# A third score buffer and one copied bank for the weighted sums in a fused attention and output kernel on eight cores

## The chip, the cores and the metric

The kernel runs on the 8 cores of one Trainium2 chip, one launch. The metric is the device time of the slowest core in microseconds. The work is split by rows of the sequence, and each core has its own inputs and outputs; the cores exchange nothing.

## The reference

One layer on x of 8192 x 4096 (f32): attention with a norm ahead of it, then a small mixture of adapters.

```python
xn = layernorm(x)                        # no weights
q = (xn @ wq).reshape(1, 8192, 32, 128)  # 32 query heads
k, v = xn @ wk, xn @ wv                  # one key and value head, 128 wide
scores = einsum('bqhd,bkd->bhqk', q, k) / sqrt(128), causal
x = x + (softmax(scores) @ v).reshape(1, 8192, 4096) @ wo
xn = layernorm(x)
base = xn @ W_base.T + b_base            # 4096 x 4096
w = top-2 softmax weights over 8 experts of xn @ W_router.T
lora = sum over e of w[e] * 2 * (xn @ lora_A[e].T) @ lora_B[e].T   # rank 16
x = x + base + lora
```

## The kernel before

Each core owns 1024 of the 8192 rows: every eighth unit of 16 rows, so that all cores have the same causal work. The stages are:

1. Own rows: norm, transpose on TensorE, queries (line 483), and beside them the keys and values of the first 8 of 16 groups of 512 rows. VectorE and ScalarE make the statistics of these early groups.
2. Attention. An **entry** e (64 of them, `NENT`) is one unit of 16 own rows with all 32 heads, 512 columns. It has key tiles 0 to e of 128 rows, taken two at a time: a **batch**, 1056 in all (`NBATCH`). For batch b TensorE makes the scores (lines 563 and, with a mask, 566), ScalarE the exponentials into the ring `uring` of 8 slots (line 756), TensorE the weighted sum of values (`weighted`, line 577). VectorE adds exponentials for the softmax's denominator: `add_quad` (line 950) two batches at a time, `end_sum` (lines 967 to 982) folds them into one of 4 `red` buffers. Their sum over rows is a product with ones (`denominators`, line 588). `invert` (lines 990, 992) transposes it and takes reciprocals; `normalise` (lines 998, 1002) spreads them and multiplies the weighted sum.
3. Output projection and adapters: 128 units of 32 products (line 647), with residual, second norm and router between them.

The order in stage 2 is written out by hand as **ticks**, one per batch. At tick b TensorE issues scores of b, the weighted sum of b-2, denominators that are due, and a piece of late work; the other engines go by the same ticks. `sum_ticks` (line 112) sets when sums, denominators and normalisations are due. `late_part` (lines 508, 759, 1007) places the keys and values of the late groups 8 to 15: one **window** of `WINDOW` = 112 ticks each, the first from tick `WINDOW_0` = 24. In a window o counts ticks. VectorE squares an eighth of the inputs at o = 1, 5, ... 29 (line 883); TensorE makes their column sums in a burst of 8 narrow products at o = 5, 9, ... 33 (lines 411, 413); small steps follow; 32 key products at o = 46 to 69 (line 531) and 32 value products at o = 75 to 98 (line 541), each 4 in 3 ticks.

In PSUM there are two score buffers `big` of two banks (`b % 2`), two banks for weighted sums in turn by entry, one for denominators, one for the late work (`kvb`). Scores of b wait for exponential b-2. The first weighted sum of an entry e waits for the normalisation of entry e-2. All queues are in order, so what stands behind a waiting instruction on its engine waits too. POOL issues the loads: late weights, then the input quarters (`load_late`, line 1151), then the output weights after the last late value product. `after_attention` (line 368) holds back the residual and further loads of stage 3 until the last normalisation.

## Time and profile before

| what | us |
| --- | --- |
| the three runs shown | 2882.19, 3317.63, 3319.87 (median 3317.63) |
| the profiled execution | 2875.18 |
| its slowest core, first to last instruction (the span) | 2873.6 |
| its other cores | 2862.0 to 2872.0 |

The profile is of one execution, on its slowest core. Engines are PE (TensorE), DVE (VectorE), ACT (ScalarE), POOL (GpSimd) and SP (SyncE); PEld is TensorE's weight load. Times are from the span's start. "Idle before" is the engine's idle time just ahead of a group of instructions, with what released it. Durations of matmuls overlap, so their pace is read from their starts. A stretch's row has the busy time of each engine in it, with the number of instructions in brackets.

### The profile page before, as it was taken

The page shows a single profiled execution, that of the slowest core. Times are in us where ns is not written, and L with a number is a line of the kernel's source. Part 1 is how long each engine was busy: PE and PEld are TensorE (multiplying, and loading weights), DVE is VectorE, ACT ScalarE, POOL GpSimd, SP SyncE. Part 2 cuts the span into 40 slices and gives each one's busy share as a digit, 9 for nine tenths or more (in the row PEclk, how much of TensorE's full clock was granted, in tenths as well). Part 3 has the DMA queues.
Part 4 walks back from the last instruction along what each step waited for, and adds up shares of the span by engine and source line. Part 5 has one row for each costly group of instructions (what it writes and reads, how often), then busy time and mean ns, then how long its engine had stood idle before and what let it go on. Part 6 is the DMA issues. An engine that isn't in the chain of part 4 may idle for free.

```text
span 2873.6 us, 41756 instructions; the slowest of 8 cores (2862.0 to 2873.6 us)
## 1 busy us (share of the span) xinstructions
PE 2711.4 (94%) x12894; PEld 1185.9 (41%) x13151; DVE 1509.6 (53%) x2148; ACT 1445.6 (50%) x1578; POOL 126.9 (4%) x245
## 2 busy tenths in 40 slices
PE   3999999997999999999999999999999998999999
PEld 2444444442333333434343433334444454544444
DVE  6676667746776767676766666651221242312121
ACT  6433333425888998999998989970000022100000
POOL 0000000000000000000000001000010000011000
PEclk8999999999999999999999999999999999999999
DMA  9977666556030302113030204219777779389832
GB/s 264 147 117 121 126 113 119 110 94 103 1 59 1 59 14 47 27 34 49 11 59 1 45 1 72 47 33 192 169 151 160 159 184 220 111 151 186 179 93 70
DMA packets 77028, 280.03 MB, mean 97 GB/s; under 512 B 8720, under 2 KB 9104, under 8 KB 62864
## 3 DMA queue, kind: packets, MB, share of 16 engines
q0 software_dynamic: 33616, 176.24, 36.6%
q1 hardware_dynamic: 38592, 84.33, 10.1%
q10 hardware_dynamic: 4608, 16.78, 2.0%
q8 instruction: 115, 1.88, 0.3%
q14 instruction: 97, 0.79, 0.1%
HBM read 417.89 MB, written 33.55 MB: 157 GB/s over the span
## 4 chain that ended last, share of the span: by engine, by line
PE 66%; ACT 15%; DVE 7%; DMA 6%; issue 5%; ACTq 1%; DVEq 0%; SPq 0%; another core or an unknown queue 0%; POOL 0%; POOLq 0%
PE big L647 28%; ACT uring L756 13%; PE big L483 13%; PE big L563 8%; PE bank L577 7%; DVE kwork L950 2%; DMA qr<-xown 2%; PE bank L462 2%; DMA xres<-xown 2%; PE big L460 2%; DMA xres<-x2scr 1%; PE bank L531 1%; DMA wq<-wqh 1%; PE bank L541 1%; PE big L566 1%
## 5 line engine op out<-in xcount | busy, mean ns | idle before, releaser
L756 ACT ACTIVATE uring<-big,shift 128x1024 bf16<-128x1024 f32 (+1 forms) x1056 | 1112.3, 1100 | 134.0 <-PE big L563 78.0
L563 PE MATMUL big<-qr,KV 128*128 128x512 bf16 x2020 | 618.6, 379 | 45.3 <-ACT uring L756 34.2
L577 PE MATMUL bank<-uring,KV 128*128 128x512 bf16 x2040 | 612.4, 379 | 8.7 <-DVE qr L1002 5.2
L647 PE MATMUL big<-xnT,qr 128*128 128x512 bf16 x2755 | 614.6, 380 | 3.3
L483 PE MATMUL big<-xnT,wq 128*128 128x512 bf16 x2003 | 455.3, 382 | 13.7 <-DVE xnT L853 6.3
L647 PEld LDWEIGHTS big<-xnT,qr 128*128 128x128 bf16 x2816 | 275.4, 98 | 329.8 <-issue 3.5
L1109 DVE TENSOR_TENSOR xsum<-big,xres 128x512 f32<-128x512 f32 x128 | 88.5, 692 | 544.4 <-PE big L654 186.4
L563 PEld LDWEIGHTS big<-qr,KV 128*128 128x128 bf16 x2080 | 171.5, 97 | 396.9 <-issue 304.4
L950 DVE TENSOR_TENSOR kwork<-kwork,uring 128x2048 bf16<-128x2048 bf16 x204 | 249.3, 1222 | 113.0 <-ACT uring L756 110.1
L577 PEld LDWEIGHTS bank<-uring,KV 128*128 128x128 bf16 x2080 | 201.7, 97 | 254.5 <-issue 11.6
L483 PEld LDWEIGHTS big<-xnT,wq 128*128 128x128 bf16 x2048 | 200.7, 99 | 254.2 <-issue 23.4
L647 PE MATMUL big<-KV,qr 128*128 128x512 bf16 x1251 | 279.6, 380 | 1.4
L950 DVE TENSOR_TENSOR kwork<-uring 128x2048 bf16<-128x2048 bf16 x144 | 176.3, 1224 | 194.6 <-ACT uring L756 194.0
L877 DVE TENSOR_TENSOR masks<-masks,kwork 128x512 f32<-128x512 f32 x240 | 166.3, 693 | 112.3 <-ACT kwork L696 112.3
L788 ACT ACTIVATE lnvn<-mvn,epst 128x1 f32<-128x1 f32 x8 | 2.4, 296 | 376.6 <-DVE negmu L1120 376.1
L647 PEld LDWEIGHTS big<-KV,qr 128*128 128x128 bf16 x1280 | 125.3, 98 | 150.8 <-issue 1.6
L696 ACT ACTIVATE kwork<-qr 128x512 f32<-128x512 bf16 x128 | 80.6, 629 | 132.1 <-DVE masks L877 93.8
L696 ACT ACTIVATE kwork<-xe 128x512 f32<-128x512 bf16 x128 | 80.7, 630 | 100.6 <-DVE masks L877 100.6
L967 DVE TENSOR_TENSOR kwork<-kwork 128x1024 bf16<-128x1024 bf16 x144 | 99.8, 693 | 30.4 <-DVE kwork L950 21.9
L686 ACT CAST qr<-big 128x512 bf16<-128x512 f32 x64 | 37.0, 579 | 103.6 <-PE big L483 103.6
L870 DVE TENSOR_TENSOR kwork<-kwork,xe 128x512 f32<-128x512 f32 x128 | 87.6, 684 | 0.0
L541 PE MATMUL bank<-xnT 128*128 128x512 bf16 x255 | 86.2, 379 | 0.1
(131 smaller groups left out, 1777.6 us busy)
## 6 DMA issues: line engine op xcount, KB each, us to landing
wq<-wqh POOLq DMA_DIRECT2D x32, 1024.0 KB, 11.6
xnT<-xt POOLq DMA_DIRECT2D x32, 1024.0 KB, 8.6
xnT<-woh POOLq DMA_DIRECT2D x48, 512.0 KB, 23.1
xnT<-wbh POOLq DMA_DIRECT2D x40, 512.0 KB, 25.7
qr<-xown SPq DMA_DIRECT2D x8, 2048.0 KB, 21.9
qr<-xt POOLq DMA_DIRECT2D x16, 1024.0 KB, 9.8
xe<-xt POOLq DMA_DIRECT2D x16, 1024.0 KB, 10.4
xres<-xown SPq DMA_DIRECT2D x64, 256.0 KB, 8.2
```

The costliest lines, as they stand in the source:

```text
L483: ins = t.matmul(qps[hid % 2], wq[ot % 2][:, c * 128:(c + 1) * 128], xnT[:, c * 1024 + hh * 512:c * 1024 + (hh + 1) * 512], start=(c == 0) ...
L541: ins = t.matmul(kvb, wkv_late(c, 1), xl[jq % NL][:, (c % 8) * 512:(c % 8 + 1) * 512], start=(c == 0), stop=(c == NCHUNK - 1))
L563: ins = t.matmul(to, key_tile(j), qr[:, 4096 + e * 512:4096 + (e + 1) * 512], start=True, stop=not masks)
L577: ins = t.matmul(ppv[e % 2], value_tile(j), u_t(b, 1, i), start=(j == 0), stop=(j == e))
L647: ins = t.matmul(yps[n % NB], raw3[:, tt, c * 128:(c + 1) * 128], ws[s % 3][:, c * 512:(c + 1) * 512], start=(c == 0), stop=(c == 31 and s ...
L696: s.activation(sqf, xe[j % 2][:, r * 512:(r + 1) * 512], AF.Square, bias=0.0, scale=1.0).then_inc(a_sqf, 1)
L756: s.activation(u_t(b, len(tiles)), big[b % 2][:, 0:n], AF.Exp, bias=shift[:], scale=SCALE).then_inc(a_exp, 1)
L870: v.tensor_tensor(kA if last else accx, accx, x, OP.add).then_inc(d_ax, 1)
L877: v.tensor_tensor(kC if last else accs, accs, sqf, OP.add).then_inc(d_as, 1)
L950: v.tensor_tensor(tsum, x, u_t(first + 2 * i, 4), OP.add).then_inc(d_red, 1)
L967: v.tensor_tensor(half, x[:, 0:1024], x[:, 1024:2048], OP.add).then_inc(d_t, 1)
L1109: v.tensor_tensor(xsum[n % 2][:], yps[n % NB], xres[n % 2][:], OP.add).then_inc(d_y, 1)
```

## The change

It moves the borders of PSUM and the order of stage 2.

- PSUM: three score buffers `big`, one bank `ppv` for weighted sums, one for late work. The denominators have no bank of their own: those of an entry, made together by one call, take the first half of the next score buffer in turn. `buffer_uses` deals the buffers out in the order of use, and `free_buffer` waits for what held it: an exponential, or the transpose of denominators.
- VectorE copies the finished weighted sum to `praw` in SBUF (`copy_weighted`), and `normalise` reads it there. The next entry's first weighted sum waits for this copy (`d_pv`) and stands two ticks behind it (`weighted_ticks`).
- The last entry's denominators come behind the first unit of stage 3.
- A window has 117 ticks and starts at tick 12. One key or value product stands in a tick; statistics bursts come 3 ticks behind their squares; VectorE's late work comes first in its tick, ahead of normalisations and additions.
- The first two late input quarters are loaded ahead of the late weights.
- In stage 1 the same products go to other banks.

```diff
@@ -118,16 +118,12 @@
         if not is_end(n):
             add.append(first + 2 * i + 1)
             continue
-        slack = 5 if e >= 12 else 3
-        a = max(last_batch(k), den[k - NRED] if k >= NRED else 0)
+        a = max(last_batch(k), den[SUMS[k - NRED][0]] if k >= NRED else 0)
         add.append(a)
-        d = max(a + slack, den[-1] + 1 if k else 0)
-        if k == SUMS_BY[e] and e >= 1:
-            d = max(d, inv[e - 1][0] + (3 if e >= 12 else 1))
-        den.append(d)
         if k == SUMS_BY[e + 1] - 1:
+            d = max(a + (5 if e >= 12 else 3), den[-1] + 1 if e else 0)
+            den.append(d)
             inv.append((d, d + 1) if e >= 12 else (d, d))
-            assert e + 2 >= NENT or inv[e][1] <= FIRST_BATCH[e + 2] + 1
...
 ADD_TICK, DEN_TICK, INV_TICK = sum_ticks()
-
-
-WINDOW = 112
-WINDOW_0 = 24
+def weighted_ticks():
+
+
+    pv, copy = [], []
+    for b, (e, tiles) in enumerate(BATCHES):
+        t = b + 2
+        if b == FIRST_BATCH[e] and e >= 1:
+            t = max(t, copy[e - 1] + 2)
+        pv.append(max(t, pv[-1] if b else 0))
+        if b + 1 == FIRST_BATCH[e + 1]:
+            copy.append(max(pv[b], INV_TICK[e - 1][1] if e else 0))
+    assert all(pv[b] <= b + NU - 2 for b in range(NBATCH))
+    return pv, copy
+
+
+PV_TICK, COPY_TICK = weighted_ticks()
+LAST_TICK = max(PV_TICK[-1], INV_TICK[-1][1], COPY_TICK[-1])
+
+
...
+def buffer_uses():
+
+
+    uses = []
+    for tick in range(LAST_TICK + 1):
+        if tick < NBATCH:
+            uses.append(("scores", tick))
+        uses += [("den", e) for e in range(NENT - 1) if DEN_TICK[e] == tick]
+    buf = {u: n % NBUF for n, u in enumerate(uses)}
+    before = {u: uses[n - NBUF] for n, u in enumerate(uses) if n >= NBUF}
+    buf["den", NENT - 1] = 2
+    before["den", NENT - 1] = [u for u in uses if buf[u] == 2][-1]
+    return buf, before
+
+
+BUF, BEFORE = buffer_uses()
...
+WINDOW = 117
+WINDOW_0 = 12
+
+
+SQUARES_AT = {1 + 4 * part: part for part in range(8)}
+STAT_AT = {4 + 4 * part: part for part in range(8)}
+STAT_COPY_AT, MEAN_AT, MEAN_COPY_AT, MEAN_SQUARE_AT, VARIANCE_AT = 33, 35, 36, 38, 40
+KEY_AT = {43 + c: c for c in range(NCHUNK)}
+INVERSE_AT, SCALED_MEAN_AT, KEYS_AT = 44, 47, 75
+VALUE_AT = {77 + c: c for c in range(NCHUNK)}
+VALUES_AT, TRANSPOSES_AT, VALUE_COPY_AT = 109, 112, 113
+
+
+def late_tick(tick):
+    return NEARLY + (tick - WINDOW_0) // WINDOW, (tick - WINDOW_0) % WINDOW
...
+        praw = right(p3, "praw", [128, 512], F32)
...
-        big = [held.enter_context(nc.psum_tensor(f"big{i}", [128, 1024], F32)) for i in range(2)]
-        bank = [held.enter_context(nc.psum_tensor(f"bank{i}", [128, 512], F32)) for i in range(4)]
+        big = [held.enter_context(nc.psum_tensor(f"big{i}", [128, 1024], F32)) for i in range(3)]
+        bank = [held.enter_context(nc.psum_tensor(f"bank{i}", [128, 512], F32)) for i in range(2)]
         qps = [big[0][:, 0:512], big[0][:, 512:1024]]
         kps = [big[1][:, 0:512], big[1][:, 512:1024]]
-        vps = [bank[0][:], bank[1][:]]
-        ppv = vps
-        den = bank[2][:]
-        kvb = bank[3][:]
-        ptx = [p[:].bitcast(BF16) for p in bank]
+        vps = [big[2][:, 0:512], big[2][:, 512:1024]]
+        ppv = bank[0][:]
+        esb = bank[0][:]
+        kvb = bank[1][:]
+        ptx = [p.bitcast(BF16) for p in (vps[0], vps[1], bank[0][:], bank[1][:])]
         yps = [big[0][:, 0:512], big[0][:, 512:1024], big[1][:, 0:512], big[1][:, 512:1024]]
...
                 def late_part(tick):
-
-                    g, o = NEARLY + (tick - WINDOW_0) // WINDOW, (tick - WINDOW_0) % WINDOW
+                    g, o = late_tick(tick)
                     if not NEARLY <= g < NGROUP:
                         return
-                    if 5 <= o < 37 and (o - 5) % 4 == 0:
-                        part = (o - 5) // 4
+                    if o in STAT_AT:
+                        part = STAT_AT[o]
                         jq = 4 * (g - NEARLY) + part // 2
...
+                def free_buffer(what, n):
+                    old = BEFORE.get((what, n))
+                    if old is None:
+                        return
+                    if old[0] == "scores":
+                        t.wait_ge(a_exp, old[1] + 1)
+                    else:
+                        t.wait_ge(d_rec, old[1] + 1)
                 def scores(b):
                     e, tiles = BATCHES[b]
@@ -552,13 +608,14 @@
                         t.wait_ge(c_mask, 32)
...
-                    if b >= 2:
-                        t.wait_ge(a_exp, b - 1)
-                    if b == FIRST_BATCH[e] and e % 4 == 0:
+                    if b == 2:
+                        t.wait_ge(d_v, NEARLY)
+                    free_buffer("scores", b)
+                    if e % 4 == 0 and e in tiles:
                         t.wait_ge(d_k, e // 4 + 1)
                         t.wait_ge(a_vt, e // 4 + 1)
                     for i, j in enumerate(tiles):
-                        to = big[b % 2][:, i * 512:(i + 1) * 512]
+                        to = big[BUF["scores", b]][:, i * 512:(i + 1) * 512]
                         masks = [m for m, on in ((padneg, j == 0), (diagneg, j == e)) if on]
                         ins = t.matmul(to, key_tile(j), qr[:, 4096 + e * 512:4096 + (e + 1) * 512],
                                        start=True, stop=not masks)
...
                 def weighted(b):
                     e, tiles = BATCHES[b]
                     t.wait_ge(a_exp, b + 1)
-                    if b == FIRST_BATCH[e] and e >= 2:
-                        t.wait_ge(d_raw, e - 1)
+                    if b == FIRST_BATCH[e] and e >= 1:
+                        t.wait_ge(d_pv, e)
                     if b == 0:
                         t.wait_ge(d_v, NEARLY)
                     for i, j in enumerate(tiles):
-                        ins = t.matmul(ppv[e % 2], value_tile(j), u_t(b, 1, i),
+                        ins = t.matmul(ppv, value_tile(j), u_t(b, 1, i),
                                        start=(j == 0), stop=(j == e))
                     ins.then_inc(p_pv, 1)
-                def denominators(k):
-                    e = SUMS[k][0]
-                    t.wait_ge(d_red, END_STEP[k] + 1)
-                    if k == SUMS_BY[e] and e >= 1:
-                        t.wait_ge(d_rec, e)
-                    if k == 0:
-                        t.wait_ge(d_var, NEARLY)
-                    t.matmul(den, ones[:], red[k % NRED][:], start=(k == SUMS_BY[e]),
-                             stop=(k == SUMS_BY[e + 1] - 1)).then_inc(p_den, 1)
-
-                done = 0
-                for b in range(NBATCH + 4):
+                def denominators(e):
+                    t.wait_ge(d_red, END_STEP[SUMS_BY[e + 1] - 1] + 1)
+                    free_buffer("den", e)
+                    for k in range(SUMS_BY[e], SUMS_BY[e + 1]):
+                        ins = t.matmul(big[BUF["den", e]][:, 0:512], ones[:], red[k % NRED][:],
+                                       start=(k == SUMS_BY[e]), stop=(k == SUMS_BY[e + 1] - 1))
+                    ins.then_inc(p_den, 1)
+
+                weighed, done = 0, 0
+                for b in range(LAST_TICK + 1):
                     if b < NBATCH:
                         scores(b)
-                    if 2 <= b < NBATCH + 2:
-                        weighted(b - 2)
-                    while done < len(SUMS) and DEN_TICK[done] <= b:
+                    while weighed < NBATCH and PV_TICK[weighed] <= b:
+                        weighted(weighed)
+                        weighed += 1
+                    while done < NENT - 1 and DEN_TICK[done] <= b:
                         denominators(done)
                         done += 1
                     if b < NBATCH:
                         late_part(b)
-                while done < len(SUMS):
-                    denominators(done)
-                    done += 1
+                assert weighed == NBATCH and done == NENT - 1
...
                 t.wait_ge(a_exp, NBATCH)
                 for n, (s, tt) in enumerate(UNITS):
+                    if n == 1:
+                        denominators(NENT - 1)
...
                         v.wait_ge(d_red, n)
                     if k >= NRED:
-                        v.wait_ge(p_den, k - NRED + 1)
+                        v.wait_ge(p_den, SUMS[k - NRED][0] + 1)
...
-                def invert(e):
-                    v.wait_ge(p_den, SUMS_BY[e + 1])
+                def copy_weighted(e):
+                    v.wait_ge(p_pv, FIRST_BATCH[e + 1])
                     if e >= 1:
                         v.wait_ge(d_raw, e)
-                    v.transpose(sinv[:], den).then_inc(d_rec, 1)
+                    v.tensor_copy(praw[:], ppv).then_inc(d_pv, 1)
+
+                def invert(e):
+                    v.wait_ge(p_den, e + 1)
+                    if e >= 1:
+                        v.wait_ge(d_raw, e)
+                    v.transpose(sinv[:], big[BUF["den", e]][:, 0:512]).then_inc(d_rec, 1)
                     v.wait_ge(d_rec, e + 1)
                     v.reciprocal(inv16[:].unsqueeze(2),
                                  sinv[:].rearrange("p (b j) -> p b j", b=16)[:, :, 0:1]).then_inc(d_ri, 1)
@@ -998,49 +1060,55 @@
                     v.transpose(sinv[:].rearrange("p (b j) -> p b j", b=16),
                                 inv16[:].unsqueeze(2).to_broadcast([128, 16, 32])).then_inc(d_rb, 1)
                     v.wait_ge(d_rb, e + 1)
-                    v.wait_ge(p_pv, FIRST_BATCH[e + 1])
+                    v.wait_ge(d_pv, e + 1)
                     v.tensor_tensor(raw3[:, tt, :].rearrange("p (h k r) -> p h k r", h=32, k=8)[:, :, k8, :],
-                                    ppv[e % 2].rearrange("p (h r) -> p h r", h=32),
+                                    praw[:].rearrange("p (h r) -> p h r", h=32),
                                     sinv[:].rearrange("p (h r) -> p h r", h=32),
                                     OP.mult).then_inc(d_raw, 1)
...
-                steps_done, inverted, normalised = 0, 0, 0
-                for b in range(INV_TICK[-1][1] + 1):
+                steps_done, inverted, normalised, copied = 0, 0, 0, 0
+                for b in range(LAST_TICK + 1):
+                    if b < NBATCH:
+                        late_part(b)
                     while normalised < NENT and INV_TICK[normalised][0] <= b:
                         if inverted == normalised:
                             invert(inverted)
                             inverted += 1
                         if INV_TICK[normalised][1] > b:
                             break
+                        if copied == normalised:
+                            copy_weighted(copied)
+                            copied += 1
                         normalise(normalised)
                         normalised += 1
+                    while copied < NENT and COPY_TICK[copied] <= b:
+                        copy_weighted(copied)
+                        copied += 1
                     while steps_done < len(STEPS) and ADD_TICK[steps_done] <= b:
                         if is_end(steps_done):
                             end_sum(steps_done)
                         else:
                             add_quad(steps_done)
                         steps_done += 1
-                    if b < NBATCH:
...
                 g.wait_ge(p_q, 64)
+                load_late(0)
+                load_late(1)
                 g.dma_start(xnT[:, 24576:32768], wkvh).then_inc(c_wkvl, 16)
-                for jq in range(4 * (NGROUP - NEARLY)):
+                for jq in range(2, 4 * (NGROUP - NEARLY)):
                     load_late(jq)
                 g.wait_ge(p_vq, 4 * (NGROUP - NEARLY))
```

TensorE at the border of two entries, before, in a key stretch (L563 scores, L577 weighted sums, L531 key products, L588 denominators; the number is that of the buffer or bank):

```order
L563 MATMUL big1<-qr,KV 128x512 x2
L577 MATMUL bank0<-uring,KV 128x512
L531 MATMUL bank3<-xnT 128x512 x2
L563 MATMUL big0<-qr,KV 128x512 x2
L577 MATMUL bank1<-uring,KV 128x512 x2
L531 MATMUL bank3<-xnT 128x512
L563 MATMUL big1<-qr,KV 128x512 x2
L577 MATMUL bank1<-uring,KV 128x512 x2
L531 MATMUL bank3<-xnT 128x512
L563 MATMUL big0<-qr,KV 128x512 x2
L577 MATMUL bank1<-uring,KV 128x512 x2
```

And after, in a value stretch (L620 scores, L634 weighted sums, L588 value products, L642 denominators):

```order
L620 MATMUL big1<-qr,KV 128x512 x2
L634 MATMUL bank0<-uring,KV 128x512 x2
L588 MATMUL bank1<-xnT 128x512
L620 MATMUL big2<-qr,KV 128x512 x2
L588 MATMUL bank1<-xnT 128x512
L620 MATMUL big0<-qr,KV 128x512 x2
L634 MATMUL bank0<-uring,KV 128x512 x4
L588 MATMUL bank1<-xnT 128x512
L620 MATMUL big1<-qr,KV 128x512 x2
L634 MATMUL bank0<-uring,KV 128x512 x2
L642 MATMUL big2<-red3,ones 128x512
L642 MATMUL big2<-red0,ones 128x512
```

Before, the weighted sums of the next entry go on in the other bank. After, one tick has none, the next has four products, and the denominators of the entry stand together in a score buffer a tick later.

VectorE at the end of an entry, before (L967 to L977 end of a sum, L950 additions, L990 to L1002 normalisation, here out of bank1):

```order
L967 TENSOR_TENSOR kwork<-kwork 128x1024
L971 TENSOR_TENSOR kwork<-kwork,uring 128x1024
L977 TENSOR_TENSOR red0<-kwork 128x512
L950 TENSOR_TENSOR kwork<-uring 128x2048
L990 STREAM_TRANSPOSE sinv<-bank2 128x512
L992 RECIPROCAL inv16<-sinv 128x16
L998 STREAM_TRANSPOSE sinv<-inv16 128x512
L1002 TENSOR_TENSOR qr<-bank1,sinv 128x32x16
```

And after (L1006 additions, L1023 to L1033 end of a sum, L1046 the copy, L1052 to L1064 normalisation):

```order
L1006 TENSOR_TENSOR kwork<-kwork,uring 128x2048 x2
L1023 TENSOR_TENSOR kwork<-kwork 128x1024
L1027 TENSOR_TENSOR kwork<-kwork,uring 128x1024
L1033 TENSOR_TENSOR red0<-kwork 128x512
L1046 COPY praw<-bank0 128x512
L1006 TENSOR_TENSOR kwork<-uring 128x2048
L1052 STREAM_TRANSPOSE sinv<-big2 128x512
L1054 RECIPROCAL inv16<-sinv 128x16
L1060 STREAM_TRANSPOSE sinv<-inv16 128x512
L1064 TENSOR_TENSOR qr<-praw,sinv 128x32x16
```

The copy is one instruction more, between the end of an entry's sums and the first addition of the next. The normalisation reads the copy, and its transpose a score buffer.

## Rows read from the trace of the kernel before

**Rows 1.** The page: busy time, a row of the 40 slices, the last chain.

```profile
PE 2711.4 (94%) x12894; PEld 1185.9 (41%) x13151; DVE 1509.6 (53%) x2148; ACT 1445.6 (50%) x1578; POOL 126.9 (4%) x245
...
ACT  6433333425888998999998989970000022100000
...
PE 66%; ACT 15%; DVE 7%; DMA 6%; issue 5%; ACTq 1%; DVEq 0%; SPq 0%; another core or an unknown queue 0%; POOL 0%; POOLq 0%
```

**Rows 2.** All instructions of line 756: duration ns min/median/max, first and last start.

```profile
L756 ACT ACTIVATE uring<-big,shift x1056: 678/1114/1138, 655.8 to 1918.3; 128x1024 bf16<-128x1024 f32 x165, 128x512 bf16<-128x512 f32 x11
```

**Rows 3.** Busy us of each engine by stretch; clock, DMA share, GB/s last.

```profile
655.80:695.50 39.70, 27.38 (x108) 10.00 (x108) 27.92 (x50) 23.93 (x24) 1.75 (x4) 0.96 1.00 165
695.50:744.50 49.00, 42.12 (x221) 15.35 (x226) 42.99 (x58) 38.80 (x40) 0.00 (x0) 1.00 0.08 17
...
833.80:974.00 140.20, 128.70 (x598) 51.43 (x608) 98.24 (x127) 120.73 (x118) 2.12 (x4) 0.99 0.18 31
974.00:1108.90 134.90, 127.16 (x595) 50.65 (x605) 94.16 (x115) 120.67 (x118) 2.12 (x4) 1.00 0.18 32
...
1243.10:1375.70 132.60, 126.51 (x593) 50.34 (x603) 89.68 (x110) 120.68 (x118) 2.12 (x4) 1.00 0.19 33
...
1776.50:1919.50 143.00, 137.74 (x554) 46.48 (x564) 90.05 (x103) 140.58 (x137) 0.00 (x0) 1.00 0.27 46
```

**Rows 4.** The same for parts of window 4: statistics, key products, value products.

```profile
1243.10:1289.00 45.90, 42.28 (x221) 15.09 (x225) 33.72 (x40) 40.28 (x40) 0.00 (x0) 1.00 0.01 1
...
1298.20:1327.80 29.60, 28.69 (x132) 12.68 (x132) 17.42 (x21) 26.78 (x27) 0.00 (x0) 1.00 0.00 1
...
1333.00:1361.70 28.70, 28.59 (x132) 12.86 (x132) 17.16 (x21) 26.21 (x26) 1.72 (x4) 1.00 0.65 104
```

**Rows 5.** Timeline behind the windows: start us, us, engine, line, operation.

```profile
1899.54 18.64 ACT L756 ACTIVATE uring<-big,shift 128x1024 bf16<-128x1024 f32 x18
...
1901.80 0.59 PE L563 MATMUL big<-qr,KV 128*128 128x512 bf16 x2
...
1902.23 0.59 PE L577 MATMUL bank<-uring,KV 128*128 128x512 bf16 x2
```

**Rows 6.** Timeline, a statistics burst with what stands ahead and behind it.

```profile
1252.78 0.38 PE L577 MATMUL bank<-uring,KV 128*128 128x512 bf16 x1
...
1253.09 0.39 PE L411 MATMUL bank<-xnT,ones 128*32 128x512 bf16 x1
...
1253.86 0.38 PE L563 MATMUL big<-qr,KV 128*128 128x512 bf16 x1 [0.16 <-issue]
```

**Rows 7.** Who waited for whom in 1243 to 1289 us: total, times, longest.

```profile
ACT uring L756 <- PE big L563: 3.3, 6, 1.1
PE big L563 <- ACT uring L756: 2.3, 9, 0.6
```

**Rows 8.** VectorE groups by line and shape: busy us, mean ns | idle before.

```profile
L883 DVE TENSOR_TENSOR xnT<-xnT 128x2048 bf16<-128x2048 bf16 x64 | 78.0, 1219 | 0.1
...
L967 DVE TENSOR_TENSOR kwork<-kwork 128x1024 bf16<-128x1024 bf16 x144 | 99.8, 693 | 30.4 <-DVE kwork L950 21.9 <-ACT uring L756 8.6
...
L977 DVE TENSOR_TENSOR red<-kwork 128x512 bf16<-128x512 bf16 x118 | 50.2, 426 | 12.3
...
L990 DVE STREAM_TRANSPOSE sinv<-bank 128x512 f32<-128x512 f32 x64 | 45.4, 710 | 6.7 <-PE bank L588 6.7
L1002 DVE TENSOR_TENSOR qr<-bank,sinv 128x512 bf16<-128x512 f32 x64 | 44.3, 692 | 11.1 <-DVE sinv L998 9.0 <-PE bank L577 2.1
```

**Rows 9.** Line 875, an f32 copy within SBUF: duration ns min/median/max.

```profile
L875 DVE COPY masks<-kwork x8: 420/420/475, 97.1 to 562.5; 128x512 f32<-128x512 f32 x8
```

**Rows 10.** Waits of the whole span: total us, times, longest.

```profile
POOL xnT L1161 <- PE bank L541: 139.1, 1, 139.1
...
PE bank L411 <- DVE xnT L883: 14.9, 14, 2.5
```

**Rows 11.** Timeline at the end of the attention stage.

```profile
1922.38 0.59 PE L588 MATMUL bank<-red,ones 128*128 128x512 bf16 x1 [2.20 <-DVE red L977]
...
1922.76 3.47 PE L647 MATMUL big<-xnT,qr 128*128 128x512 bf16 x9
```

60 lines of the change are left out of this document (29 added, 31 removed).

## The prediction

> **What bounds the kernel now.** I read the page first: TensorE is busy for 94% of 2873.6 us, and in the 40 slices ScalarE is at 8 or 9 tenths for a long time only in the middle [rows 1]. That is the attention stage, the only one in which the change moves much. It runs from the first exponential at 655.8 us to the last at 1918.3 us: 1262.5 us for 1056 batches ("ticks") [rows 2]. The chain that ended last lies for 66% on TensorE and for 15% on ScalarE [rows 1]: the path changes hands in this stage.
>
> Next the busy time by stretch [rows 3]. From tick 24 on there are eight windows of 112 ticks, in each of which one group of late keys and values is made beside the attention. Windows 2 to 7 run from 974.0 to 1776.5 us: 133.8 us each, 1.19 us a tick (window 1 140.2, window 4 132.6). Behind them 137 exponentials take 143.0 us, 1.043 us a tick. ScalarE alone could go at 18.64 / 18 = 1.036 us a tick [rows 5], so the tail is bound by ScalarE and the windows are not.
>
> What bounds a window is seen in its parts, taken for window 4 [rows 4]. A matmul costs 0.216 us when they follow one another: a tick's two for scores start at 1901.80, its two weighted sums at 1902.23 [rows 5], so a tick without late work is 4 x 0.216 = 0.862 us of TensorE. In the key stretch (24 ticks, 32 more products) TensorE has 20.7 + 6.9 us, and 1.1 for the 5 matmuls of denominators and masks that stand there, 28.7 us, and it took 29.6; the value stretch took 28.7. There TensorE is the bound. In the statistics stretch (37 ticks) eight bursts cost 0.65 us each: the last product starts at 1252.78, the burst at 1253.09, the next scores at 1253.86, 1.08 us, of which 0.216 are the product's own and some 0.2 aren't there in every burst [rows 6]. TensorE has 31.9 + 5.2 + 9 x 0.216 = 39.0 us there, ScalarE 38.3, VectorE 33.7 busy, and it took 45.9. No engine is full: about 7 us a window go to engines that wait for each other. The waits name them: ScalarE for scores, TensorE for an exponential [rows 7]. With two score buffers the scores of tick b wait for exponential b-2, so a burst on TensorE starves ScalarE and then the reverse.
>
> **The change part by part.**
> *Third score buffer.* Scores of tick b wait for exponential b-3. It removes the mutual wait where buffers have room: at most 7 us in each of eight windows, 56 us; in the key and value stretches nearly nothing, since TensorE is full.
>
> *Late ticks.* A window becomes 117 ticks, the first starts at tick 12, and one key or value product stands in each of 64 ticks instead of 4 in 3. The tail shrinks from 137 to 108 ticks. By the same prices, a window's parts are: statistics, 33 ticks, 28.5 + 5.2 + 8 x 0.216 = 35.4 us (TensorE); 10 ticks of ScalarE with its copies, logarithm and exponential, 12.9; two product stretches of 32 ticks, 27.6 + 6.9 + 1.4 = 35.9, with the 0.9 and 0.0 by which the old ones exceeded their sums scaled up, 73.0 together; 2 and 8 ticks of ScalarE, 2.1 and 8.9. Together 132.3 us for 117 ticks, if nothing waits.
>
> *VectorE.* It gains one copy of 128x512 f32 out of the bank per entry, 64 in all. The trace has no such copy. The nearest rows are the f32 product that reads the bank, 0.69 us, and an f32 copy between SBUF tiles, 0.42 us [rows 9]. I take 0.69, the row that reads the same memory; the whole is 27 to 44 us on VectorE. The other end is below nothing for the path: a bank is free sooner. In the K and V stretches VectorE is busy for 17 of 29 us [rows 4], and that idle time hides it. In the statistics stretch it is not hidden well: 33.7 us busy in 37 ticks, of which squares 8 x 1.22 = 9.8 [rows 8]; the rest scaled to 33 ticks is 21.3, the copies of 1.6 entries 1.1: 32.2 us, with some 40 gaps of 0.06 about 34.7 against TensorE's 35.4. Two engines both full don't meet perfectly: I add 3 us a window, between 0 (perfect) and 7 (as now). So 135.3 us a window.
> The trace prices the copy. The Trainium skill ("VectorE: DVE Perf Modes", section "The perf-mode tier table") says that an f32 operand in PSUM runs at the plain rate, which would point to the 0.69 end; the same page's "Rules for kernel authors" advises copying out of PSUM first only where many operations follow. Here one follows, so by that rule the copy is pure cost, as in the rival "VectorE takes over" below.
>
> *The first entries.* They are short, so the chain per entry (transpose 0.71, a short reciprocal, transpose 0.71, product 0.69) [rows 8] fills VectorE: in the first 61 ticks, 88.7 us, it is busy for 27.9 + 43.0 = 70.9 us [rows 3]. Both kernels do their first eight squares in these 61 ticks. 13 copies add 9.0 us: 79.9 us, and with some 120 gaps of 0.06 about 87. I take 94 us, that is 5 more than now; the ends are 80 (the third buffer pays here too) and 100 (copies and squares fully in line). The products of the remaining 68 ticks of this window cost 132.3 - 35.4 - 12.9 - 6.8 = 77.2 us.
>
> *One bank for the weighted sums.* New wait: the first weighted sum of an entry waits for the copy. It stands two ticks behind it, and its tick holds four products after a tick with none. Queued behind it on TensorE are all later scores, and for those ScalarE waits. VectorE sums up the entry's end (0.69 + 0.43 us [rows 8], up to 2.3), then copies 0.69, so the copy lands 2.2 to 3.6 us after the entry's last exponential; TensorE, which waits there for the third exponential of the next entry at the least, comes to the product three ticks of 1.13 us, 3.4 us, after it. So nothing on most entries; up to 1 us, if squares stand ahead too. It is inside the 3 us.
>
> *Denominators in a lent buffer.* The number of matmuls is the same (151). For three ticks after them two buffers are left, as now; scores three ticks later wait for VectorE's transpose, some 2 us away. Cost 0 to 0.7 us per entry, and I take 0, covered by the slack of a tick.
>
> *Ends.* The last denominator goes behind the first product unit, so TensorE no longer stands 2.20 us for it [rows 11]: -2.2. The residual loads start some 5 us later, VectorE's first sum too; TensorE needs it only before its fifth unit, 27 us on. The output weights are loaded once the late values are done: 149 ticks before the end now, POOL having waited 139.1 us for it [rows 10], 117 after. Loading takes some 40 us (DMA share 0.27 of the tail's 143 us [rows 3]), so nothing. In the head the first two input quarters go ahead of the weights in POOL's queue, which is right for squares at tick 13; nothing.
>
> **Sum.** 94 + 77.2 + 7 x 135.3 + 108 x 1.043 = 1230.9 us from first to last exponential, against 1262.5: -31.6; with the end -33.8. The profiled execution took 2875.18 us, of which 2873.6 is the span, so 2841. That execution lies 0.2% below the lowest of the three runs (2882.19); the median shown, 3317.63, is 15% above it and not of the same kind, so nothing here is scaled to it.
>
> **The rivals.**
> 1. *The third buffer pays in full.* No 3 us a window and the head at 80: 94 becomes 80 and 7 x 3 goes, -35 more, so 2806; with TensorE's full stretches averaged against ScalarE's some 10 less. For it: no engine's own work fills 90% of the statistics stretch now, and TensorE's wait for squares is 14.9 us in all [rows 10]. Against: VectorE then has less than 1 us to spare there.
> 2. *VectorE takes over* (the other side). The copy stands behind an addition of 1.22 us or squares of 1.22 us at most entries, so TensorE stands at its first weighted sum, and cannot go on to scores. It decides once the copy lands later than 3.4 us after the entry's last exponential. One such instruction ahead costs about 1 us at 63 entries, 63 us, less the 34 gained: 2904, slower by 1%; with both ahead 2960. For it: statistics stretches and the head. Against: product stretches, half the ticks, leave VectorE 40% idle.
> 3. *The wait only moves.* The two-buffer ticks after each denominator, 3 of some 16, and the wait for their transpose keep the old coupling, 7 us a window; then 7 x 4 more: 2869, no change.
>
> **How the numbers follow.** A measurement of this kernel tells about 2% (57 us) from no change. Forecast (2825 to 2870): 0.46. Rival 1: 0.27, nearly all of it faster by over 2%. Rival 2: 0.14, half of it slower by over 2%. Rival 3: 0.13. Faster by over 2% 0.28, within 2% 0.64, slower 0.08. Range 2797 to 2893: it takes in rival 1 to its floor and the mild half of rival 2.
>
> **What would show it.** In the profile after: windows of 117 ticks at 134 to 138 us; statistics stretch at 38 us for 33 ticks; the first 61 ticks not shorter than now; VectorE busy some 40 us more in all, copies at 0.69 us; the stage ended by some 108 ticks at 1.04 us; TensorE with little wait on the new copy. Wrong if TensorE waits over 20 us for the copy in all, if the head is 10 us shorter, or if a window takes under 132 or over 140 us.

## The result and the profile after

The change did not make the kernel faster: 2884.28 us (median of 18 runs, 2880.2 to 3112.74) against 2879.41 (median of 18, 2873.03 to 3319.87), ratio 1.0023 with an interval of 1.0015 to 1.0031. The forecast was 2841. The profiled execution took 2884.53 us; the span of its slowest core, core 5, is 2882.7. The runs far above the median are disturbed ones (a lower TensorE clock on all cores of a die), and no ratio here rests on them.

The page after, with the same rows as [rows 1]:

```profile
PE 2704.6 (94%) x13151; PEld 1202.6 (42%) x13151; DVE 1550.3 (54%) x2212; ACT 1434.3 (50%) x1578; POOL 126.6 (4%) x245
...
ACT  6433334425888898989898999960000032100000
...
PE 59%; DVE 13%; ACT 11%; DMA 9%; issue 6%; DVEq 1%; ACTq 0%; SPq 0%; POOL 0%; POOLq 0%
```

In the chain that ended last VectorE has 13% where it had 7%, and TensorE 59% where it had 66%: more of the path lies on VectorE. The exponentials, as in [rows 2]:

```profile
L812 ACT ACTIVATE uring<-big,shift x1056: 678/1114/1329, 653.6 to 1918.4; 128x1024 bf16<-128x1024 f32 x165, 128x512 bf16<-128x512 f32 x11
```

First to last is 1264.8 us, against 1262.5 before and 1230.9 in the sum. Busy time by stretch, for [rows 3]: the first 61 ticks in two parts, the rest of window 0, windows 1, 2 and 4, the tail:

```profile
653.60:675.10 21.50, 15.48 (x55) 5.49 (x54) 16.80 (x31) 11.58 (x13) 1.71 (x4) 0.84 0.99 155
675.10:752.10 77.00, 61.84 (x290) 23.12 (x289) 65.04 (x96) 52.95 (x53) 0.00 (x0) 0.93 0.30 53
752.10:837.80 85.70, 78.24 (x353) 33.94 (x350) 63.25 (x88) 71.67 (x70) 2.12 (x4) 0.98 0.27 50
837.80:985.00 147.20, 131.66 (x633) 55.41 (x632) 107.71 (x141) 125.09 (x124) 2.11 (x4) 0.99 0.15 29
985.00:1120.20 135.20, 128.28 (x624) 53.65 (x622) 101.33 (x126) 124.72 (x124) 2.11 (x4) 1.00 0.17 32
...
1259.20:1395.40 136.20, 128.80 (x625) 53.67 (x623) 97.30 (x117) 124.50 (x124) 2.11 (x4) 1.00 0.17 32
...
1806.10:1919.50 113.40, 108.11 (x445) 37.01 (x443) 72.85 (x85) 108.50 (x109) 0.00 (x0) 1.00 0.41 67
```

The tail is as long as was forecast (112.3 us from its first exponential to the last, 112.6 forecast). The head is 98.5 us (94 forecast), the rest of window 0 85.7 (77.2), window 1 147.2 (135.3), windows 2 to 7 135.2 to 139.0. In window 4, for [rows 4]:

```profile
1259.20:1300.00 40.80, 36.24 (x205) 13.34 (x204) 34.24 (x40) 34.11 (x35) 0.00 (x0) 1.00 0.00 1
1311.00:1348.30 37.30, 35.67 (x164) 15.78 (x165) 24.62 (x31) 35.00 (x36) 0.00 (x0) 1.00 0.00 1
1351.20:1387.10 35.90, 35.35 (x165) 15.90 (x163) 23.46 (x30) 33.83 (x33) 1.86 (x4) 1.00 0.47 89
```

The statistics part takes 40.8 us (38 forecast) and has 4.6 us outside TensorE's busy time (3.6 before). The waits say for whom, from 653 to 1919 us and, below them, before the change:

```profile
ACT uring L812 <- PE big L620: 124.9, 163, 3.9
PE bank L634 <- DVE praw L1046: 61.8, 58, 2.7
DVE sinv L1052 <- PE big L642: 29.8, 39, 3.4
...
PE big L620 <- ACT uring L812: 1.0, 2, 0.6
```

```profile
ACT uring L756 <- PE big L563: 78.0, 181, 3.3
...
PE big L563 <- ACT uring L756: 34.2, 120, 0.8
```

The third buffer did what it is for: ahead of scores TensorE waits 1.0 us in all for an exponential, where it waited 34.2, and 2.1 more ahead of denominators. In place of that stand 61.8 us at 58 of 63 entries, for the copy. ScalarE pays too: its wait for scores grew from 78.0 to 124.9 us. One of them, at the end of entry 40 (weight loads left out; line 588 is value products, 620 scores, 634 weighted sums, 1006 `add_quad`, 1023 to 1038 `end_sum`, 1046 the copy):

```profile
1213.64 1.22 DVE L1006 TENSOR_TENSOR kwork<-kwork,uring 128x2048 bf16<-128x2048 bf16 x1
...
1214.95 0.38 PE L634 MATMUL bank<-uring,KV 128*128 128x512 bf16 x1
...
1215.03 0.69 DVE L1023 TENSOR_TENSOR kwork<-kwork 128x1024 bf16<-128x1024 bf16 x1 [0.17 <-DVE kwork L1006]
...
1215.83 0.43 DVE L1035 TENSOR_TENSOR red<-kwork 128x512 bf16<-128x512 bf16 x1
1216.03 0.59 PE L620 MATMUL big<-qr,KV 128*128 128x512 bf16 x2
1216.36 0.42 DVE L1038 TENSOR_TENSOR red<-red,uring 128x512 bf16<-128x512 bf16 x1
1216.70 0.68 DVE L1046 COPY praw<-bank 128x512 f32<-128x512 f32 x1
1217.53 1.02 PE L634 MATMUL bank<-uring,KV 128*128 128x512 bf16 x4 [0.90 <-DVE praw L1046]
```

Entry 40's last exponential ends at 1213.53. The bank has its last value at 1215.33 (1214.95 + 0.38). The copy could start there, but it stands in VectorE's queue behind three instructions of `end_sum` and starts at 1216.70. TensorE is through with its scores at 1216.62, stands for 0.90 us, and starts the next entry's weighted sums at 1217.53, 0.15 us behind the copy's end at 1217.38.

### The profile page after: what moved, and what is told of

It reads as the page before. It is cut to its first block, busy times and chain, and to the rows that moved or that the text cites. A ratio compares the mean times of both kernels' runs of the same rounds, so it can differ in the third digit from the quotient of the medians.

```text
span 2882.7 us, 42118 instructions; the slowest of 8 cores (2861.7 to 2882.7 us)
## 1 busy us (share of the span) xinstructions
PE 2704.6 (94%) x13151; PEld 1202.6 (42%) x13151; DVE 1550.3 (54%) x2212; ACT 1434.3 (50%) x1578; POOL 126.6 (4%) x245
## 4 chain that ended last, share of the span: by engine, by line
PE 59%; DVE 13%; ACT 11%; DMA 9%; issue 6%; DVEq 1%; ACTq 0%; SPq 0%; POOL 0%; POOLq 0%
PE big L703 25%; PE big L533 12%; ACT uring L812 9%; PE bank L634 8%; PE big L620 6%; DMA xres<-xown 4%; DVE kwork L1006 3%; DMA x2q<-x2scr 2%; DMA qr<-xown 2%; DVE kwork L1023 2%; DMA wq<-wqh 2%; PE big L510 1%; PE big L512 1%; DVE praw L1046 1%; PE big L642 1%
## 5 line engine op out<-in xcount | busy, mean ns | idle before, releaser
L812 ACT ACTIVATE uring<-big,shift 128x1024 bf16<-128x1024 f32 (+1 forms) x1056 | 1101.5, 1114 | 147.5 <-PE big L620 124.9
L634 PE MATMUL bank<-uring,KV 128*128 128x512 bf16 x2080 | 617.1, 382 | 67.4 <-DVE praw L1046 61.8
L620 PE MATMUL big<-qr,KV 128*128 128x512 bf16 x2080 | 633.6, 381 | 5.2 <-PE bank L463 2.8
L634 PEld LDWEIGHTS bank<-uring,KV 128*128 128x128 bf16 x2080 | 189.2, 98 | 360.5 <-issue 187.2
L620 PEld LDWEIGHTS big<-qr,KV 128*128 128x128 bf16 x2080 | 198.5, 98 | 270.4 <-issue 53.3
L1006 DVE TENSOR_TENSOR kwork<-kwork,uring 128x2048 bf16<-128x2048 bf16 x204 | 249.4, 1223 | 96.4 <-ACT uring L812 94.9
L1006 DVE TENSOR_TENSOR kwork<-uring 128x2048 bf16<-128x2048 bf16 x144 | 176.3, 1225 | 149.9 <-ACT uring L812 148.6
L1023 DVE TENSOR_TENSOR kwork<-kwork 128x1024 bf16<-128x1024 bf16 x144 | 99.7, 693 | 28.8 <-DVE kwork L1006 22.5
L588 PE MATMUL bank<-xnT 128*128 128x512 bf16 x256 | 97.0, 379 | 3.9 <-DVE kwork L955 3.9
L579 PE MATMUL bank<-xnT 128*128 128x512 bf16 x256 | 97.8, 382 | 0.5 <-DVE kwork L946 0.4
```

The source lines that it names most:

```text
L579: ins = t.matmul(kvb, wkv_late(c, 0), xl[jq % NL][:, (c % 8) * 512:(c % 8 + 1) * 512], start=(c == 0), stop=(c == NCHUNK - 1))
L588: ins = t.matmul(kvb, wkv_late(c, 1), xl[jq % NL][:, (c % 8) * 512:(c % 8 + 1) * 512], start=(c == 0), stop=(c == NCHUNK - 1))
L620: ins = t.matmul(to, key_tile(j), qr[:, 4096 + e * 512:4096 + (e + 1) * 512], start=True, stop=not masks)
L634: ins = t.matmul(ppv, value_tile(j), u_t(b, 1, i), start=(j == 0), stop=(j == e))
L812: s.activation(u_t(b, len(tiles)), big[BUF["scores", b]][:, 0:n], AF.Exp, bias=shift[:], scale=SCALE).then_inc(a_exp, 1)
L1006: v.tensor_tensor(tsum, x, u_t(first + 2 * i, 4), OP.add).then_inc(d_red, 1)
```

## The experiments

Stage times below are first to last exponential, the mean of the eight cores, since the slowest core is not always the same one: before 1263.9, after 1263.9. "Stage 3" is from the first output unit to the end of the span: before 948.8, after 954.6. Each ratio is to the kernel before, run on the same chip. Experiments 1 to 4, 5 to 8, and 9 and 10 ran on three chips, on which the kernel before took 2877.5, 2873.7 and 2872.4 us, so stage times of different groups compare to a few us only.

**1. The copy first.** The last step of `end_sum` is due two ticks later, so the copy stands ahead of it in VectorE's queue.

```diff
-        add.append(a)
-        if k == SUMS_BY[e + 1] - 1:
+        last = k == SUMS_BY[e + 1] - 1
+        add.append(a + 2 if last and e >= 12 else a)
+        if last:
```

> The changed kernel, with the last sum of an entry (from entry 12 on) put two ticks later on VectorE, so that the copy of the weighted sum stands ahead of it. Theory A (what the third buffer gives is given back in TensorE's wait for the copy, 62 us, which is late only because it stands behind the end of the sum): that wait falls below 20 us, the attention stage from 1264 to 1215 to 1235 us, the time 30 to 50 us below the changed kernel. Rival R (the stage is held by the engines' total work and the wait moves elsewhere): the wait falls, but the stage stays within 10 us of 1264.

Measured: ratio 0.9889 (0.9871 to 0.9907), about 2844.5 us; stage 1224.3, 39.6 less than the change as it was. Its waits in 653 to 1919 us, and the same place of entry 40 in its timeline:

```profile
PE bank L635 <- DVE praw L1047: 10.0, 12, 2.3
```

```profile
1197.77 0.69 DVE L1047 COPY praw<-bank 128x512 f32<-128x512 f32 x1 [0.65 <-PE bank L635]
...
1198.38 0.68 DVE L1024 TENSOR_TENSOR kwork<-kwork 128x1024 bf16<-128x1024 bf16 x1
...
1198.73 1.03 PE L635 MATMUL bank<-uring,KV 128*128 128x512 bf16 x4
```

Now VectorE waits 0.65 us for the bank instead of TensorE for VectorE, and the weighted sums start with no wait shown. The place of one instruction in a queue is worth 39.6 us. Entries below 12 keep the old order.

**2. The last denominators ahead of unit 0.** For the output stage, which took 5.8 us more than before.

```diff
-                    if n == 1:
+                    if n == 0:
                         denominators(NENT - 1)
```

> The changed kernel, with the last entry's denominators ahead of the first output unit, as before the change. Theory A (late residual loads make TensorE wait in its first units of the output stage): the stage behind the attention goes from some 957 back to 949 us on the slowest cores, TensorE's wait for the first sums of VectorE (8 us) goes, 2 us come back ahead of the first unit: 4 to 6 us below the changed kernel. Rival R (the difference in that stage is chance of the loads): within 2 us of the changed kernel.

Measured: ratio 1.0011 (1.0000 to 1.0022). Stage 3 is back at 949.5 us, but the gap between the last exponential and the first unit is 6.0 us instead of 1.9. So 5.1 won and 4.1 lost, where 2 had been expected to be lost: the place causes most of the 5.8 us, and this is no remedy.

**3. The ticks alone.** The kernel before with the new tick table, VectorE's late work first and the load order; two score buffers, two banks, no copy.

```diff
-WINDOW = 112
-WINDOW_0 = 24
+WINDOW = 117
+WINDOW_0 = 12
...
+KEY_AT = {43 + c: c for c in range(NCHUNK)}
...
-                    for c in range(NCHUNK):
-                        if o != 46 + c * 3 // 4:
-                            continue
+                    if o in KEY_AT:
```

> The kernel before, two score buffers and two banks for weighted sums, with only the table of late ticks, the load order and VectorE's order of late work of the change. Theory A (the ticks help, the copy hurts): a tail of 108 ticks, windows of 117 ticks at 138 us: 10 to 20 us below the kernel before. Rival R (the ticks are what keeps the stage at 1264 us): no gain, or slower.

Measured: ratio 0.9933 (0.9915 to 0.9951); stage 1242.8 us, 21.1 less than before. Its waits:

```profile
ACT uring L767 <- PE big L574: 81.2, 160, 3.0
...
PE big L574 <- ACT uring L767: 26.9, 85, 1.1
```

The even table is worth two thirds of the stage's forecast gain (31.6 us) without any third buffer.

**4. The buffers alone.** The changed kernel with the table of before (112 ticks from tick 24, four products in three ticks).

```diff
-WINDOW = 117
-WINDOW_0 = 12
+WINDOW = 112
+WINDOW_0 = 24
...
-KEY_AT = {43 + c: c for c in range(NCHUNK)}
+KEY_AT = {c: 46 + c * 3 // 4 for c in range(NCHUNK)}
```

> The changed kernel with the old table of late ticks (windows of 112 ticks from tick 24). Theory A: TensorE still waits some 60 us for the copy, and the tail of 137 ticks at 1.04 us is back: 5 to 20 us above the changed kernel. Rival R (the ticks are what hurts): 10 us or more below the changed kernel.

Measured: ratio 1.0038 (1.002 to 1.0057); stage 1265.5 us, stage 3 959.4. The wait has the same size with another table; why stage 3 takes 4.8 us more than after the change stays open:

```profile
PE bank L636 <- DVE praw L1048: 61.8, 47, 3.2
```

**5. A short copy in the same place.** The copy takes 16 of 512 columns, and `normalise` multiplies these for all heads; the other 496 columns of the weighted sum are left out of the output.

```diff
-                    v.tensor_copy(praw[:], ppv).then_inc(d_pv, 1)
+                    v.tensor_copy(praw[:, 0:16], ppv[:, 0:16]).then_inc(d_pv, 1)
```

> The changed kernel, with a copy of 16 of the 512 columns of the weighted sum in its old place on VectorE (the normalisation multiplies these 16 for all heads, so 496 of 512 columns of each weighted sum are left out). It separates the copy's length from its place. Theory A (its place behind the end of the sum counts): the copy takes about 0.2 in place of 0.69 us, TensorE still waits for it, 0.5 us less at each of 58 entries, so 62 falls to some 30 us, and the stage from 1264 to 1235 to 1245 us. Rival L (the copy's own length is the cost): the wait falls below 10 us and the stage below 1225 us.

Measured: one run of 2848.22 us beside 2873.7 for the kernel before. From its groups and its waits:

```profile
L1046 DVE COPY praw<-bank 128x16 f32<-128x16 f32 x64 | 10.7, 167 | 0.1
```

```profile
PE bank L634 <- DVE praw L1046: 34.8, 42, 2.2
```

The stage is 1232.9 us. With the copy cut from 684 to 167 ns, TensorE still waits 34.8 us at 42 entries, so more than half of the wait is for what stands ahead of the copy. The whole copy, moved, brings more (1224.3) than the short one in its old place, though that too brings 31.0 us of the stage: length and place add up in one and the same arrival.

**6. The weighted sums a tick later.** The other way to keep the two apart: TensorE comes to them three ticks behind the copy's tick.

```diff
-            t = max(t, copy[e - 1] + 2)
+            t = max(t, copy[e - 1] + (3 if e >= 13 else 2))
```

> The changed kernel, with the first weighted sum of an entry three ticks behind the copy in place of two (from entry 13 on), and nothing moved on VectorE. Theory A (TensorE, with three buffers, comes to the copy about 1 us too early): the wait falls from 62 to under 20 us, the attention stage to 1225 to 1240 us, 25 to 40 us below the changed kernel. Rival R (the bunch of six products, or the three ticks with two buffers left, take it back): the stage stays within 10 us of 1264.

Measured: ratio 0.9929 (0.9911 to 0.9946); the stage is 1235.7, 28.2 less, and the wait is 26.3 us, where less than 20 was expected:

```profile
PE bank L634 <- DVE praw L1046: 26.3, 33, 2.3
```

One tick of distance takes away about 0.6 of the 61.8 us.

**7. A later start.** Experiment 1 with 115 ticks from tick 24, so that squares don't fall among the shortest entries.

```diff
-WINDOW = 117
-WINDOW_0 = 12
+WINDOW = 115
+WINDOW_0 = 24
```

> The run with the copy ahead of the last sum, and windows of 115 ticks from tick 24 in place of 117 from tick 12. Theory D (VectorE is full in the short entries, so squares among them cost what they take): window 0, 153 us there, falls to about 140, the first 61 ticks from 95.5 to about 91 us, the other windows lose nothing a tick (131 us for 115 ticks), the tail of 112 ticks takes 4 us more: 5 to 12 us less in all. Rival (the head costs the same wherever the squares stand): within 3 us.

Measured: ratio 0.988 (0.9862 to 0.9898); the interval overlaps that of experiment 1: no gain shown. The parts are read from experiment 8, which has the same table: window 0 is 143.6 us instead of 153.3, the head 92.7 instead of 95.5, but the stage is only 1.2 us shorter (1223.1), not 5 to 12. With 12 ticks more ahead of window 0 and a tail of 112 ticks, what the head gives back the rest takes.

**8. The last denominators inside unit 0.** Experiment 7 with them behind the 12th of the unit's 32 products.

```diff
-                    if n == 1:
-                        denominators(NENT - 1)
...
+                        if n == 0 and c == 12:
+                            denominators(NENT - 1)
```

> The same as e7_start_24, with the last entry's denominators after the twelfth product of the first output unit, in place of behind the whole unit. Theory A (late residual loads meet the weight loads and hold TensorE in its first units): the stage behind the attention goes from 954 back to 948 or 949 us on the mean of the cores without the 4 us that standing for the denominators cost: 5 to 8 us less than e7_start_24. Rival R: within 2 us.

Measured: ratio 0.9862 (0.984 to 0.9883), 2832.6 to 2836.2 us, some 4 below experiment 7 (5 to 8 were expected; the two intervals overlap). Stage 3 takes 949.0 us and the gap is 1.9: both ends are had at once, which experiment 2 could not. These are means: on the slowest core TensorE still waits 6.2 us for the first sums.

**9. Two score buffers, all else as in experiment 1.** Scores go by turns to buffers 0 and 1, denominators always to buffer 2.

```diff
-    buf = {u: n % NBUF for n, u in enumerate(uses)}
-    before = {u: uses[n - NBUF] for n, u in enumerate(uses) if n >= NBUF}
+    buf = {u: u[1] % 2 if u[0] == "scores" else 2 for u in uses}
+    before = {u: (u[0], u[1] - (2 if u[0] == "scores" else 1)) for u in uses
+              if u[1] >= (2 if u[0] == "scores" else 1)}
```

> The run with the copy ahead of the last sum (e1), but scores in two buffers in turn, the third held for denominators alone: the order of all instructions stays. Theory A (the third buffer ends the mutual wait of TensorE and ScalarE once the copy is out of the way): the wait of scores for an exponential, 1 us with three buffers, is back at 25 to 35 us, and the attention stage goes from 1224 to 1240 to 1250 us. Rival N (the gain of e1 over the ticks alone has other reasons): the stage stays within 5 us of 1224.

Measured: ratio 0.9999 (0.9988 to 1.001); stage 1258.7 us, 34.4 more than experiment 1 and more than the 1240 to 1250 expected. The old wait is back:

```profile
PE big L622 <- ACT uring L814: 37.8, 130, 1.4
...
PE bank L636 <- DVE praw L1048: 8.6, 7, 2.3
```

**10. Bursts a tick later.** Experiment 8 with each statistics burst four ticks behind its squares instead of three, and the small steps behind them.

```diff
-STAT_AT = {4 + 4 * part: part for part in range(8)}
+STAT_AT = {5 + 4 * part: part for part in range(8)}
```

> e8_den_inside with the statistics bursts and the small steps behind them one tick later, so four ticks behind their squares. Theory B (the statistics stretches stand on VectorE's squares, 14 us of wait in all): that wait falls below 5 us and the stage from 1223 by 5 to 10 us. Rival V (VectorE is full in these stretches, so the wait only moves to the copy and the denominators): within 4 us.

Measured: ratio 0.9859 (0.9837 to 0.988), about 2831 us, the fastest here, but the interval overlaps that of experiment 8. Waits of experiment 8, then of 10:

```profile
PE bank L462 <- DVE xnT L940: 14.1, 16, 3.0
...
PE bank L635 <- DVE praw L1047: 11.2, 11, 2.3
...
PE big L643 <- DVE red L1039: 6.9, 12, 2.2
```

```profile
PE bank L635 <- DVE praw L1047: 13.2, 15, 2.3
...
PE big L643 <- DVE red L1039: 10.6, 14, 2.2
```

The wait for squares falls from 14.1 to 5.0 us, those for copies and `red` grow by 5.7, and the stage is 2.2 us shorter (1220.9), as the rival had it. Most of this wait only moves.

**The ledger of the attention stage** (means of cores):

| step | us | from |
| --- | --- | --- |
| even ticks alone | -21.1 | 3 against before |
| one bank with a copy (ahead of the sum's last step), denominators together in a buffer of their own | +15.9 | 9 against 3 |
| third score buffer, denominators lent one | -34.4 | 1 against 9 |
| copy behind the end of the sum | +39.6 | after against 1 |
| sum | 0.0 | after against before (1263.9 both) |

Each row compares two neighbours of one chain, so the rows add up to 0.0 of themselves, and what a part is worth in another order of the chain is not shown: under the old table (experiment 4) all the rest of the change gives +1.6. Beside the stage stand +5.8 in stage 3, -2.5 in the gap and +1.3 ahead of the first exponential (650.7 and 652.0), against +4.5 between the mean spans of the cores (2867.8 and 2872.3).

Experiments 1, 3, 6, 7, 8 and 10 beat both kernels, 3 and 6 by 0.7% against the kernel before, 8 and 10 by 1.4% (some 40 us).

## Why the prediction was wrong, by its steps

It gave 2841, and the kernel takes 2884; inside the range and on the "no change" side, but the forecast gain of 34 us isn't there. Three steps failed, and the first two make the 33.9 us by which the stage (1264.8) misses its sum (1230.9).

- *One bank for the weighted sums: "nothing on most entries".* This failed by most. The working had the copy land 2.2 to 3.6 us after the entry's last exponential, and TensorE arrive 3.4 us after it, and took the second number as the later one. The first number is late in its range and often beyond it: from entry 12 on the copy ends 3.4 us (median; 3.0 to 4.6 for eight entries in ten) after the last exponential, entry 40's 3.9. The second is too late: TensorE is through with the scores ahead 2.8 us (2.2 to 3.0) after it, entry 40's 3.1. The error is in "waits there for the third exponential of the next entry at the least". The last scores ahead of the weighted sum are those of the fourth tick behind the entry's last, and by the rule that the prediction itself states (scores of b wait for exponential b-3) they need the first exponential of the next entry only; with two buffers they would need the second. So the buffer that was being costed also lets TensorE come sooner to the new wait, and the cover was worked out at the pace of ticks. The traces bear this out: with two buffers and the same order (experiment 9) TensorE is through with these scores 3.3 us (2.8 to 3.5) after the last exponential, with three (experiment 1) 2.8. (Two buffers with the copy last weren't run.) The arrival is not the whole of it: in experiment 6 TensorE comes 3.4 us after the last exponential, as the working had it, and still waits 26.3 us in all, as many copies end later than that. The wait of 61.8 us passes the 20 us that the prediction named as its own refutation, and experiments 1, 5 and 6 cut it to 10.0, 34.8 and 26.3. Moving the copy took away 51.8 us of this wait and 39.6 us of the stage.
- *The first entries.* 94 us taken, 98.5 measured (98.4 as a mean), inside the ends of 80 and 100. With the copy first it is 95.5. The products behind them took 85.7, not 77.2, and window 1 147.2: short entries have a copy every few ticks, and the sum gave window 0's second part and window 1 the price of a late window. That window 1 is dearer stood in [rows 3] (140.2 before, against 133.8 for the later ones) and wasn't carried over. These three terms are 4.5 + 8.5 + 11.9 = 24.9 us of the miss; the six windows from 2 on are 821.1 against 811.8, 9.3 us, and the tail gives 0.3 back. How much of each is due to the copy's place from entry 12 on is told by experiment 1 (means of cores): window 0 9 us, window 1 4, windows 2 to 7 23, the tail 4. Most of the 10.0 us of wait that it leaves stand at entries below 12, and what they cost the head is not shown.
- *Ends: residual loads "so nothing".* The gap shrank by 2.5 us (2.2 forecast), but stage 3 took 5.8 more. The sum said that TensorE needs VectorE's first sum only 27 us on. It is not the first load that is late, though. The last normalisation, which lets the loads go, waits for the last entry's denominators, and these stand behind unit 0:

```profile
1928.40 0.72 DVE L1052 STREAM_TRANSPOSE sinv<-big 128x512 f32<-128x512 f32 x1 [5.29 <-PE big L642]
...
1931.30 0.80 SPq L1292 DMA_DIRECT2D xres<-xown  x2
...
1934.64 4.26 POOL L1229 DMA_DIRECT2D KV<-woh  x8
...
1952.86 0.69 DVE L1177 TENSOR_TENSOR xsum<-big,xres 128x512 f32<-128x512 f32 x1 [14.90 <-DMA xres<-xown]
```

  VectorE gets the third residual tile only at 1952.86, and TensorE waits:

```profile
PE big L703 <- DVE xsum L1177: 8.8, 3, 7.1
```

  Experiments 2 and 8 bring stage 3 back to 949.5 and 949.0 (means of cores) by issuing earlier, while the runs that keep the place have 951.6 to 959.4, which shows that the place of the denominators is the cause. The eight weight loads of line 1229 are issued from 1934.64 on, ahead of the third residual load (1936.29); that they hold it up is argued, and wasn't tried alone.

What held, with its number:

- The copy takes 684 ns, 0.69 taken. The Trainium skill ("VectorE: DVE Perf Modes", "The perf-mode tier table", under "Why PSUM operands drop a tier") puts an f32 operand in PSUM at the plain rate, and the trace agrees: 128x512 in 684 ns, where the f32 copy within SBUF took 420 [rows 9]. VectorE is busy 40.7 us more (1509.6 to 1550.3), "some 40". The advice of the Trainium skill ("VectorE: DVE Perf Modes", "Rules for kernel authors"), to copy out of PSUM first only ahead of many operations, would make this copy pure cost. Experiments 3 and 9 put copy, single bank and the new place of the denominators at +15.9 us together, and experiment 1 against 9 shows that the buffer bought with them returns 34.4.
- A window's floor of 132.3 us: with the copy out of the way windows 2 to 7 take 132.0 to 134.9 (experiment 1), 133.1 in the mean. So the floor held, and of the 3 us a window that were added for VectorE 0.8 are used; with the copy in its place the mean is 136.9.
- The third buffer was given at most 56 us, 7 in each of eight windows, less the 3 that it was thought to leave. Measured 34.4 over the whole stage, of which 23.0 in windows 2 to 7 and 6.0 in the tail, where nothing was given.
- The tail: 108 ticks in 112.3 us (mean), 112.6 forecast; but experiment 1 has it in 108.7, so 3.6 of the 112.3 are the copy's, and the agreement is luck: two misses cancel. The working read ScalarE's own pace from a kernel with two score buffers, 18.64 / 18 = 1.036 us a tick [rows 5]. With three it is lower:

```profile
1859.74 29.94 ACT L812 ACTIVATE uring<-big,shift 128x1024 bf16<-128x1024 f32 x30
```

  These are 29.94 / 30 = 0.998 us each. From start to start in the tail (medians of full batches) it is 0.996 to 0.997 after the change and in experiments 1, 2, 4, 5, 6, 8 and 10, all with three score buffers, and 1.045 in the kernels with two (before, experiments 3 and 9). So the tail before was not bound by ScalarE alone.

Rival 2 named what happened: TensorE stands at its first weighted sum and cannot go on to scores. It gave 63 us for it, and the waits add up to 61.8. What stands ahead is the end of the entry's sum, at nearly every entry, where the rival wanted an addition or squares; and its total of 2904 is 20 too high, as the copy's place costs the stage 39.6 us. Rival 1's 2806 stays out of reach even with the copy first (2844). Rival 3 is refuted by the 1.0 us that TensorE waits for an exponential ahead of scores.

## What to carry to other kernels

When a buffer is added, work out again when each engine comes to every wait behind it: the arrival that covered a new wait may have been set by the scarcity that is now gone. An instruction that only frees a shared bank belongs ahead of everything that isn't needed sooner on its in-order engine; here that was worth 39.6 us, more than the third buffer (34.4) and more than cutting the copy to a quarter of its time (31.0). The pace of an engine that takes its input out of few buffers is not its own pace: ScalarE's fell from 1.045 to 0.996 us with one more. A change of several parts that sums to nothing is worth taking apart: here two good parts (-55.5 us) hid behind one ordering (+39.6) and one honest price (+15.9).

## What was unexpected in the hardware's numbers

- A copy from PSUM of 16 f32 columns takes 167 ns, of 512 columns 684. A line through the two has 1.04 ns a column and 150 ns that don't depend on it, so shortening a small copy soon stops paying.
- In the tail with three score buffers a full exponential stands in the trace for 1.19 us, yet one starts every 0.996 us: neighbours overlap by some 0.19 us. With two buffers it is 1.11 and 1.045 us, an overlap of 0.06.
- TensorE's granted clock in the head: 0.96 and 1.00 before [rows 3], 0.84 and 0.93 after, means between its levels of 1.2 and 2.4 GHz. Over the first 90 us of the stage the eight cores show 0.96 to 1.00 before and 0.91 to 0.96 after, with TensorE busy for 71.5 and 69.6 us in the mean and waiting for VectorE for 14.2 and 16.2. From a mean of 0.98 to one of 0.93 is some 3.5 us of the 70 that TensorE is busy there, an estimate from these rows; no run held the rest equal. Why the clock is lower stays open: experiment 3 has TensorE wait as long for VectorE there (15.8 us) and shows 0.94 to 1.00, experiment 1 (15.5 us) 0.91 to 0.96. So a part of the head's 95.5 us in experiment 1 stays open too.
